# Products of constants on TensorE in the waits of a one-core, four-layer kernel

## The chip, the cores and the metric

One core of a Trainium2 chip runs the whole program. The metric is the device time of one execution in microseconds, as a median of several executions. Three executions of the kernel before took 864.92, 860.31 and 864.62 us, so its median is 864.62 us.

## The reference

The input is `x` of 8 batches by 256 tokens by 128 features, and a context `ctx_1024` of the same shape. Four layers are added to `x` one after the other, each on a layer norm of the running sum:

```
x = x + _L0_xattn_ref(_layernorm(x, axis=-1), ctx_1024, ctx_1024, mask_BxS2_bk0, ...)
x = x + _L0_ffn_ref(_layernorm(x, axis=-1), L0_ffn_w_gate, L0_ffn_w_up, L0_ffn_w_down)
x = x + _L1_xattn_ref(_layernorm(x, axis=-1), ctx_1024, ctx_1024, L1_xattn_igate_w, ...)
x = x + _L1_ffn_ref(_layernorm(x, axis=-1), L1_ffn_router_w, L1_ffn_router_b, ...)
```

The first is attention with 16 heads of 8 features over the context, under a mask of keys. The second is a dense layer (gate, up, down) whose activations are quantised to 16 bits by one scale for each whole tensor and whose weights are quantised to 4 bits. The third is an mLSTM cell (8 heads of 16 features, gates from `x` and the context, a causal decay matrix). The fourth is a router that picks 2 of 4 experts for each token, and each expert is self-attention over the tokens that picked it.

## The kernel before

The kernel is written engine by engine. A `Block` holds one instruction stream for each engine, and a block ends when every engine has drained. Within a block the engines wait for each other by semaphores. So the order of the work on an engine is the order in which the code issues it, and a block ends with its slowest engine.

**The blocks, in order.** `prepare` loads the inputs, builds the constants (among them `ident`, a 128 by 128 identity in float32, and `ident_b`, the same in bfloat16) and makes the first norm. `attention("a")` is the first layer. `ffn` has two blocks: in the first (L1236 on) VectorE finishes the norm, TensorE transposes the 16 normalised tiles (L1276), and one scale for the whole tensor is made. `scale_tensor` (L1190) is TensorE's part of that: it transposes a column of maxima, so that VectorE can reduce it. VectorE then rounds the transposed activations (L1253, L1256), and the block ends. The second block of `ffn` (L1295) makes the gate and up products (L1311, 24 of them, each of 128 by 512 outputs in float32), their copies (ScalarE, L1339), the rounding steps, and the down products (L1326). `mlstm` has a set-up block (L1513): gate sums (L1610), norm, transposes of the tiles (L1619), a chain of VectorE steps on the gates (L1538 to L1567), a transpose of the running maxima (L1627), and a trip of the gate rows through DRAM (L1636, waited for by SyncE at the block's end). The block after it loads these rows (L1675) and then runs the 8 batches: exponents (L1695 to L1699), scores (L1708, L1709), values (L1721). `norm_block` (L597) is the norm before the experts, with 16 transposes on TensorE (L626). `attention("e")` is the expert layer.

**Attention** runs `N` units (a batch, or a batch and an expert) through software-pipelined steps `u`. A step has 8 slots `s`. In step `u` TensorE multiplies keys by queries for unit `u` (`by_key`, L845), the by-query scores for the row maxima of unit `u + 2` (`by_query`, L860), values of `u` (L885), and projects keys and queries for unit `u + 4` (`project_kq`, L833 and L834) and values for `u + 3` (`project_v`, L824). The steps from -4 to -1 only fill the pipeline. In steps -2 and -1 there is no `by_key` yet, and TensorE makes products of `ident_b` in its place already (`idle_product`, L869, 64 rows by 256 columns). In step -3 each attention does extra work (`cfg.extra.tensor`): in the first one transposes of weights, in the expert one the router, `Router.tensor`: four products of the router weights (L1912), four transposes (L1917), and, after some 4 us of VectorE work that picks the experts, two transposes of the mask (L1921). The mask then goes through VectorE (L2006) and SyncE's queue into the rows that `by_query` reads. `project_kq` of step -3 waits for ScalarE's copy of the values (L961) that `project_v` made just before.

Of the kernel before, what the change touches and what calls it, by code (L numbers as in the profile page):

```python
# [25 lines left out]
P = 128  # L26
B, S, D = 8, 256, 128
KT = S // P
NT = B * KT
# [205 lines left out]
def wait_units(eng, s, per, u, extra=0):  # L235

    if isinstance(u, int):
        value = per * u + extra
        if value > 0:
            eng.wait_ge(s, value)  # L240
    else:
        eng.wait_ge(s, u * per + extra)
# [303 lines left out]
HALF = NT // 2  # L546
# [25 lines left out]
        v.tensor_scalar(out, src, t.moments[:, n, 0:1], t.rstd[:, n:n + 1], ALU.subtract, ALU.mult).then_inc(v_done, 1)  # L572


def norm_vector(v, t, v_done, p_done, dst=None, stats=(0, 1), between=None):

    for h in stats:
        norm_stats(v, t, v_done, h, h * NORM_HALF)
    if between:
        between()  # L580
    for h in range(2):
        norm_apply(v, t, v_done, p_done, h, dst)
# [9 lines left out]
def norm_block(nc, t, name, dst):  # L592

    filled, v_zeros = t.sem(f"{name}_filled"), t.sem(f"{name}_v_zeros")
    v_done, p_done, pe_done = t.ln3_done, t.ln3_pow, t.sem(f"{name}_T")
    sc = t.ps_sc[:, :, :].rearrange("p a n -> p (a n)")
    with nc.Block() as block:  # L597
        @block.vector
        def _(v):
            norm_vector(v, t, v_done, p_done, stats=(1,))  # L600
            v.wait_ge(pe_done, 2)
            v.tensor_copy(dst[:, 1024:2048], sc[:, 1024:2048])

        @block.gpsimd
        def _(pool):
            norm_gpsimd(pool, t, v_done, p_done, (1,))
            pool.wait_ge(p_done, 2)
            under_q = fills(t)[0]
            fill(pool, under_q, filled, 0)
            pool.wait_ge(filled, 1)  # L610
            pool.wait_ge(v_zeros, 1)
            fill_ones(pool, t, filled, 1)

        @block.scalar
        def _(act):
            fill_k(act, t)
            behind_v = t.va[:, :, :, :, :, :].rearrange("p b k h s q -> p (b k h s q)")
            act.activation(behind_v, t.zero[:, 0:1].to_broadcast(list(behind_v.shape)), ACT.Copy).then_inc(v_zeros, 1)
            act.wait_ge(pe_done, 1)
            act.activation(dst[:, 0:1024], sc[:, 0:1024], ACT.Copy)  # L620

        @block.tensor
        def _(pe):
            for n in range(NT):
                pe.wait_ge(v_done, NORM_STEPS - NT + n + 1)
                mm = pe.transpose(sc[:, n * P:(n + 1) * P], t.xn[:, n, :], t.ident[:, :])  # L626
                if n % 8 == 7:
                    mm.then_inc(pe_done, 1)

# [47 lines left out]
def attention(nc, t, nm, n_units, cfg):  # L679
# [24 lines left out]
    columns = lambda j, at, n: slice(j * HS + at, j * HS + at + n)  # L704
# [66 lines left out]
    with nc.Block() as block:  # L771
        @block.tensor
        def _(pe):
            def step(u, j):
# [52 lines left out]

                def project_kq():
                    w = cfg.weight(u + 4, j)
                    wait_units(pe, v_out, 1, u + 4)  # L830
                    if not cfg.static_batches and j == 0:
                        wait_group(pe, xb_in, u + 4)
                    pe.matmul(pj_k, t.wk[:, w, :], cfg.src_kv(u + 4), start=True, stop=True)  # L833
                    pe.matmul(pj_q, t.wq[:, w, :], cfg.src_q(u + 4), start=True, stop=True).then_inc(proj_qk, 1)  # L834
# [349 lines left out]
def scale_tensor(pe, t, q, src, n, m=0):  # L1184


    pe.wait_ge(q.v_done, n)
    cols = src.shape[1]
    for c in range(cols):
        mm = pe.matmul(t.ps_pj[:, c * P:(c + 1) * P], src[:, c:c + 1].to_broadcast([P, P]), t.ident[:, :],  # L1190
                       start=True, stop=True)
    mm.then_inc(q.pe_done, 1)
# [19 lines left out]
def ffn(nc, t):  # L1212
# [8 lines left out]
    with ExitStack() as c:  # L1221
# [14 lines left out]
        with nc.Block() as block:  # L1236
            @block.vector
            def _(v):
                xn = t.xn[:, :, :].rearrange("p n d -> p (n d)")
                norm_stats(v, t, q.v_done, 1, NORM_HALF + HALF)  # L1240
                v.tensor_reduce(peak[:, 0:1], xn[:, 0:TOK // 2], AX_X, ALU.max, apply_absolute_value=True)
                norm_apply(v, t, q.v_done, p_done, 1)
                v.wait_ge(q.v_done, NORM_STEPS)
                v.tensor_reduce(peak[:, 1:2], xn[:, TOK // 2:TOK], AX_X, ALU.max, apply_absolute_value=True
                                ).then_inc(q.v_done, 1)
                v.wait_ge(q.v_done, NORM_STEPS + 1)
                v.tensor_reduce(peak[:, 2:3], peak[:, 0:2], AX_X, ALU.max).then_inc(q.v_done, 1)
                scale_vector(v, t, q, X_Q, N_MAX)
                n = N_MAX + SCALE_STEPS
                for half in range(2):  # L1250
                    cols = slice(1024 * half, 1024 * (half + 1))
                    v.wait_ge(x_T, half + 1)
                    v.tensor_scalar(t.xnT[:, cols], sc[:, cols], inv[:, X_Q:X_Q + 1], MAGIC, ALU.mult, ALU.add  # L1253
                                    ).then_inc(q.v_done, 1)
                v.wait_ge(q.v_done, n + 2)
                v.tensor_scalar(t.xnT[:, :], t.xnT[:, :], MAGIC, scale[:, X_Q:X_Q + 1], ALU.subtract, ALU.mult)  # L1256

            @block.gpsimd
            def _(pool):
                pool.memset(t.row_fill[:, :], 0.0).then_inc(row_fill, 1)  # L1260
                pool.wait_ge(row_fill, 1)
                pool.memset(t.row_fill[0:2 * 3, :], BF16_ONES)
                norm_gpsimd(pool, t, q.v_done, p_done, (1,), 2 * NORM_HALF + HALF)

            @block.scalar
            def _(act):
                for home in t.mk:
                    words = home.bitcast(F32)
                    act.activation(words, t.zero[:, 0:1].to_broadcast(list(words.shape)), ACT.Copy).then_inc(mk_zero, 1)

            @block.tensor
            def _(pe):
                for n in range(NT):
                    if n >= HALF:
                        pe.wait_ge(q.v_done, NORM_STEPS - NT + n + 1)
                    mm = pe.transpose(sc[:, n * P:(n + 1) * P], t.xn[:, n, :], t.ident[:, :])  # L1276
                    if n % 8 == 7:
                        mm.then_inc(x_T, 1)
                scale_tensor(pe, t, q, peak[:, 2:3], N_MAX)

# [175 lines left out]
def mlstm(nc, t):  # L1458
# [15 lines left out]
    with ExitStack() as c:  # L1474
# [38 lines left out]
        with nc.Block() as block:  # L1513
# [90 lines left out]
            @block.tensor  # L1604
            def _(pe):
                def gate_sums(n):

                    for ty, dst in ((1, f_ps), (0, i_ps)):
                        for j in range(GRP):
                            mm = pe.matmul(dst[j * QUAD:(j + 1) * QUAD, :], t.gw[:, n, ty, :],  # L1610
                                           (t.ctxT if n else t.xnT)[:, j * PAIR:(j + 1) * PAIR],
                                           start=(n == 1), stop=(n == 0))
                    return mm

                gate_sums(1)
                gate_sums(2)
                for n in range(NT):
                    pe.wait_ge(n_done, NORM_STEPS - NT + n + 1)
                    mm = pe.transpose(sc[:, n * P:(n + 1) * P], xp[:, n * D:(n + 1) * D], t.ident[:, :])  # L1619
                    if n % 8 == 7:  # L1620
                        mm.then_inc(x_T, 1)
                pe.wait_ge(xT_act, 1)
                pe.wait_ge(xT_dve, 1)
                gate_sums(0).then_inc(gate_ps, 1)
                pe.wait_ge(g_dve, 9)
                for n in range(2 * KT):
                    mm = pe.transpose(t.ps_pj[:, n * P:(n + 1) * P], cs[:, n * P:(n + 1) * P], t.ident[:, :])  # L1627
                mm.then_inc(top_T, 1)

            @block.sync  # L1630
            def _(sp):
# [244 lines left out]
def router(nc, t, ctx):  # L1876
# [31 lines left out]
    class Router:  # L1908
        @staticmethod
        def tensor(pe):  # L1910
            for j in range(GRP):
                mm = pe.matmul(t.ps_av[j * QUAD:(j + 1) * QUAD, :], t.rw[:, :], t.xnT[:, j * QTOK:(j + 1) * QTOK],  # L1912
                               start=True, stop=True)
            mm.then_inc(pe_done, 1)
            pe.wait_ge(a_done, 1)
            for n in range(QTOK // P):
                mm = pe.transpose(t.ps_av[:, n * P:(n + 1) * P], t.avs[:, n * P:(n + 1) * P], t.ident[:, :])  # L1917
            mm.then_inc(pe_done, 1)
            pe.wait_ge(v_done, 10)
            for k in range(KT):  # L1920
                mm = pe.transpose(mask_ps[:, k * P:(k + 1) * P], mask[:, k, :], t.ident[:, :])  # L1921
            mm.then_inc(pe_done, 1)
# [143 lines left out]
```

## Time and profile before

| | us |
|---|---|
| median of the three runs | 864.62 |
| profiled execution, its own time | 864.84 |
| its span, first to last instruction | 862.9 |
| TensorE matmul busy | 697.2 (81%) |
| VectorE busy | 676.2 (78%) |
| ScalarE busy | 518.0 (60%) |
| GpSimd busy | 244.3 (28%) |

The span lies within the execution's own time, with 1.9 us around it. The page divides the span into 40 slices of 21.6 us each, gives the busy share of each engine in them, and gives the clock that TensorE was granted, as a share of its full 2.4 GHz. The other level is 1.2 GHz, shown as 0.50. Over the whole span the mean granted clock was 0.887. Matmuls are pipelined and their ends are modelled, so the start of the next instruction tells more of a matmul's cost than its own duration.

### The profile page before, as it was taken

The page shows a single profiled execution, that of the slowest core. Times are in us where ns is not written, and L with a number is a line of the kernel's source. Part 1 is how long each engine was busy: PE and PEld are TensorE (multiplying, and loading weights), DVE is VectorE, ACT ScalarE, POOL GpSimd, SP SyncE. Part 2 cuts the span into 40 slices and gives each one's busy share as a digit, 9 for nine tenths or more (in the row PEclk, how much of TensorE's full clock was granted, in tenths as well). Part 3 has the DMA queues.
Part 4 walks back from the last instruction along what each step waited for, and adds up shares of the span by engine and source line. Part 5 has one row for each costly group of instructions (what it writes and reads, how often), then busy time and mean ns, then how long its engine had stood idle before and what let it go on. Part 6 is the DMA issues. An engine that isn't in the chain of part 4 may idle for free.

```text
span 862.9 us, 20111 instructions
## 1 busy us (share of the span) xinstructions
PE 697.2 (81%) x7169; PEld 372.4 (43%) x7169; DVE 676.2 (78%) x1417; ACT 518.0 (60%) x667; POOL 244.3 (28%) x236
## 2 busy tenths in 40 slices
PE   3499999949106468836989999999999999999996
PEld 2334444424006156613445444454454444544443
DVE  7677888355997948884688889889888888898861
ACT  3205676745652434432367777777777777777775
POOL 4242336200000003353252423424324234234200
PEclk9657999968657769955699999999999999999998
DMA  6122221005300222001222222222222222222200
GB/s 191 37 57 58 70 54 31 3 0 95 52 0 1 55 78 60 4 1 40 59 63 69 58 64 68 65 62 63 62 69 63 56 72 64 58 72 61 70 3 7
DMA packets 89153, 45.65 MB, mean 53 GB/s; under 512 B 12744, under 2 KB 87048, under 8 KB 89098
## 3 DMA queue, kind: packets, MB, share of 16 engines
q1 hardware_dynamic: 89098, 44.93, 20.8%
q8 instruction: 34, 0.56, 0.3%
q14 instruction: 21, 0.17, 0.1%
HBM read 4.30 MB, written 1.84 MB: 7 GB/s over the span
## 4 chain that ended last, share of the span: by engine, by line
PE 31%; DVE 11%; issue 6%; SPq 3%; ACT 2%; DMA 1%; DVEq 1%; POOL 0%; ACTq 0%
PE ps_av L885 10%; DVE row_max L1017 8%; PE ps_sc L845 7%; PE ps_mx L860 4%; PE ps_pj L833 2%; SPq L1130 2%; PE ps_pj L810 2%; PE ps_pj L834 2%; DVE rden L1035 1%; PE ps_pj L824 1%; DMA region<-unit_work 1%; DVE attn_o L1043 1%; DVE max_split L1027 1%; ACT prob L1005 1%; PE ps_pj L783 1%
## 5 line engine op out<-in xcount | busy, mean ns | idle before, releaser
L1017 DVE TENSOR_REDUCE row_max<-ps_mx 128x2 f32<-128x512 f32 x640 | 405.1, 682 | 68.3 <-PE ps_mx L860 65.1
L1005 ACT ACTIVATE prob<-ps_sc 128x1024 f32<-128x1024 f32 x320 | 322.2, 1024 | 61.9 <-PE ps_sc L845 55.2
L860 PE MATMUL ps_mx<-region 62*128 62x256 bf16 x1280 | 229.5, 284 | 19.2 <-DVE row_max L1017 13.1
L845 PE MATMUL ps_sc<-region 64*128 64x256 bf16 x1280 | 216.2, 274 | 0.4 <-ACT prob L1005 0.4
L885 PE MATMUL ps_av<-prob,v_aug 128*32 128x256 f32 x2560 | 173.4, 385 | 2.8 <-ACT prob L1005 2.3
L1102 POOL TENSOR_TENSOR unit_work<-unit_work,zero_col 128x512 bf16<-128x512 f32 x40 | 41.6, 1040 | 343.7 <-ACT unit_work L981 343.7
L845 PEld LDWEIGHTS ps_sc<-region 64*128 64x128 bf16 x1280 | 92.8, 94 | 93.2 <-issue 74.8
L860 PEld LDWEIGHTS ps_mx<-region 62*128 62x128 bf16 x1280 | 81.3, 96 | 65.9 <-DVE row_max L1017 56.0
L885 PEld LDWEIGHTS ps_av<-prob,v_aug 128*32 128x32 f32 x2560 | 65.6, 109 | 67.2 <-issue 23.6
L1104 POOL TENSOR_TENSOR unit_work<-unit_work 128x512 f32<-128x512 f32 x40 | 47.3, 1184 | 3.1
L957 ACT ACTIVATE attn_oT<-ps_pj 128x256 f32<-128x256 f32 x32 | 12.3, 384 | 59.1 <-PE ps_pj L802 59.1
L1108 POOL TENSOR_TENSOR unit_work<-unit_work 128x512 bf16<-128x512 f32 x40 | 46.7, 1167 | 3.1
L1826 DVE TENSOR_TENSOR region<-ps_mx,region 128x384 f32<-128x384 f32 x64 | 33.4, 546 | 15.7 <-PE ps_mx L1709 14.1
L589 POOL TENSOR_TENSOR norm_rstd<-norm_rstd,minus_half 128x8 f32<-128x8 f32 x8 | 13.5, 1692 | 113.3 <-DVE norm_rstd L562 113.3
L1106 POOL TENSOR_TENSOR unit_work<-unit_work,zero_col 128x512 bf16<-128x512 f32 x40 | 42.0, 1051 | 3.1
L1777 ACT ACTIVATE region<-ps_sc 128x768 f32<-128x768 f32 x32 | 25.2, 811 | 20.5 <-PE ps_sc L1699 17.0
L961 ACT ACTIVATE v_aug<-ps_pj 128x256 f32<-128x256 f32 x40 | 15.2, 379 | 33.6 <-PE ps_pj L824 33.6
L979 ACT ACTIVATE unit_work<-ps_pj,bk_col 128x256 f32<-128x256 f32 x40 | 19.0, 474 | 26.4 <-PE ps_pj L834 24.1
L1190 PE MATMUL ps_pj<-ident,f_peaks 128*128 128x128 f32 x8 | 2.8, 444 | 39.6 <-DVE f_peaks L1431 16.9
L869 PE MATMUL ps_sc<-ident_b 64*128 64x256 bf16 x128 | 34.1, 370 | 0.0
L1035 DVE RECIPROCAL rden<-ps_pj 128x32 f32<-128x32 f32 x40 | 13.5, 339 | 26.1 <-PE ps_pj L795 26.1
L795 PE MATMUL ps_pj<-ident,attn_av 128*128 128x128 f32 x160 | 25.9, 284 | 8.9 <-DVE max_split L1029 3.8
(279 smaller groups left out, 1018.3 us busy)
## 6 DMA issues: line engine op xcount, KB each, us to landing
region<-unit_work SPq DMA_DIRECT2D x528, 64.0 KB, 2.1
prob<-unit_work SPq DMA_DIRECT2D x24, 64.0 KB, 2.4
v_aug<-unit_work SPq DMA_DIRECT2D x24, 64.0 KB, 2.4
region<-max_split SPq DMA_DIRECT2D x80, 8.0 KB
out<-x_normed SPq DMA_DIRECT2D x8, 128.0 KB, 1.8
mlstm_rows<-m_a_parts SPq DMA_DIRECT2D x1, 384.0 KB, 2.4
mlstm_rows<-m_m_parts SPq DMA_DIRECT2D x1, 384.0 KB, 2.3
region<-ctx_tok_T SPq DMA_DIRECT2D x24, 8.0 KB
```

What stands on the lines that cost most here:

```text
L795: mm = pe.transpose(t.ps_pj[:, k * S + half * P:k * S + (half + 1) * P], t.avs[:, half * S + k * P:half * S + (k + 1) * P], t.ident[:, :])
L845: mm = pe.matmul(t.ps_sc[:, s % 2, hl * S:(hl + 1) * S], t.ks[low:low + ROWS, columns(j, at + k * P, P)], t.qs[low:low + ROWS, columns(j, ...
L860: mm = pe.matmul(t.ps_mx[:, half % 2, hl * S:(hl + 1) * S], t.qs[low:low + MAX_ROW, columns(j2, at + qt * P, P)], t.ks[low:low + MAX_ROW, ...
L869: pe.matmul(t.ps_sc[:, s % 2, hl * S:(hl + 1) * S], t.ident_b[low:low + ROWS, :], t.ident_b[low:low + ROWS, :].unsqueeze(1).to_broadcast([ ...
L885: mm = pe.matmul(t.ps_av[hl * QUAD:(hl + 1) * QUAD, g // 2 * S:(g // 2 + 1) * S], v_aug, t.prob[:, s % 4, hl * S:(hl + 1) * S], start=(odd ...
L1005: act.activation(t.prob[:, s % 4, :], t.ps_sc[:, s % 2, :], ACT.Exp).then_inc(prob, 1)
L1017: v.tensor_reduce(t.mx[:, j % 2, o, 2 * pair:2 * pair + 2, qt], t.ps_mx[:, half % 2, :].rearrange("p (h k) -> p h k", h=2), AX_X, ALU.max) ...
L1102: pool.tensor_tensor(part(0), src, zeros, ALU.add).then_inc(split_1, 1)
L1104: pool.tensor_tensor(t.rest[:, :, :], src, part(0), ALU.subtract).then_inc(split_r, 1)
L1106: pool.tensor_tensor(part(1), t.rest[:, :, :], zeros, ALU.add).then_inc(split_2, 1)
L1108: pool.tensor_tensor(part(2), t.rest[:, :, :], part(1), ALU.subtract).then_inc(split_3, 1)
L1826: v.tensor_tensor(cmat[:, h, :], t.ps_mx[:, h % 2, 0:3 * P], dec[:, h // 2 % 2, h % 2, :], ALU.mult).then_inc(prod, 1)
```

## The change

A helper `idle_products` issues `n` matmuls of `ident_b` against `ident_b` repeated to 512 columns, into a PSUM bank that nothing reads at that time. Calls of it are put into five places: `norm_block`, `project_kq` of step -3 of both attentions, the first block of `ffn`, the set-up block of `mlstm`, and the router. Nothing is removed or moved, no wait is added, and the results don't change. The steps with by-query scores get no call.

```diff
+def idle_products(pe, t, n, dst, columns=4 * P):
+
+    for _ in range(n):
+        pe.matmul(dst[:, 0:columns], t.ident_b[:, :],
+                  t.ident_b[:, :].unsqueeze(1).to_broadcast([P, columns // P, P]), start=True, stop=True)
...
@@ norm_block
+            spare = t.ps_mx[:, 1, :]
+            idle_products(pe, t, 3, spare)
             for n in range(NT):
                 pe.wait_ge(v_done, NORM_STEPS - NT + n + 1)
                 mm = pe.transpose(sc[:, n * P:(n + 1) * P], t.xn[:, n, :], t.ident[:, :])
                 if n % 8 == 7:
                     mm.then_inc(pe_done, 1)
+                if n in (HALF - 2, NT - 1):
+                    idle_products(pe, t, 7 if n < HALF else 3, spare)
...
@@ project_kq
+                    if isinstance(u, int) and u == -3:
+                        idle_products(pe, t, 1, t.ps_mx[:, 1, :])
                     wait_units(pe, v_out, 1, u + 4)
...
@@ ffn, first block
                     mm = pe.transpose(sc[:, n * P:(n + 1) * P], t.xn[:, n, :], t.ident[:, :])
                     if n % 8 == 7:
                         mm.then_inc(x_T, 1)
+                        idle_products(pe, t, 6 if n < HALF else 2, t.ps_mx[:, 1, :])
                 scale_tensor(pe, t, q, peak[:, 2:3], N_MAX)
+                idle_products(pe, t, 16, t.ps_mx[:, 1, :])
...
@@ mlstm, set-up block
                 mm.then_inc(top_T, 1)
+                idle_products(pe, t, 16, t.ps_av)
...
@@ Router.tensor
             mm.then_inc(pe_done, 1)
+            idle_products(pe, t, 2, t.ps_mx[:, 1, :])
             pe.wait_ge(a_done, 1)
             for n in range(QTOK // P):
                 mm = pe.transpose(t.ps_av[:, n * P:(n + 1) * P], t.avs[:, n * P:(n + 1) * P], t.ident[:, :])
             mm.then_inc(pe_done, 1)
+            idle_products(pe, t, 15, t.ps_mx[:, 1, :])
             pe.wait_ge(v_done, 10)
```

## Rows read from the trace of the kernel before

**Rows 1.** The page, granted clock in tenths, 40 slices of the span.

```profile
PEclk9657999968657769955699999999999999999998
```

**Rows 2.** Stretches: busy us (instructions) by engine, granted clock, DMA share, GB/s.

```profile
60.00:62.00 2.00, 1.81 (x15) 0.39 (x12) 1.80 (x4) 0.00 (x0) 1.84 (x3) 0.50 0.40 101
...
199.70:199.75 0.05, 0.05 (x1) 0.05 (x1) 0.00 (x0) 0.05 (x1) 0.00 (x0) 0.86 0.70 164
...
288.45:288.50 0.05, 0.00 (x0) 0.00 (x0) 0.05 (x1) 0.00 (x0) 0.00 (x0) 0.60 0.00 0
291.85:291.90 0.05, 0.05 (x8) 0.00 (x0) 0.05 (x1) 0.05 (x1) 0.00 (x0) 0.77 0.00 0
```

**Rows 3.** Instructions by line: ns min/median/max, first and last start in us.

```profile
L444 PE MATMUL ps_sc<-ident,x_normed x16: 272/418/418, 19.6 to 22.5; 128*128 128x128 f32 x16
...
L626 PE MATMUL ps_sc<-ident,x_normed x16: 417/462/475, 382.7 to 389.8; 128*128 128x128 f32 x16
```

**Rows 4.** Timeline of PE, dense layer and a gate sum: start, us, what, idle before.

```profile
180.73 1.94 PE L1276 MATMUL ps_sc<-ident,x_normed 128*128 128x128 f32 x8 [0.78 <-PEq L771]
185.28 2.27 PE L1276 MATMUL ps_sc<-ident,x_normed 128*128 128x128 f32 x8 [2.60 <-DVE x_normed L572]
188.51 0.79 PE L1190 MATMUL ps_pj<-ident,f_peak 128*128 128x128 f32 x2 [0.97 <-DVE f_peak L1247]
194.16 12.01 PE L1311 MATMUL ps_sc<-x_normed_T,w_gate_T 128*128 128x512 f32 x21 [4.85 <-PEq L1236]
...
289.24 3.21 PE L1610 MATMUL ps_mx<-x_normed_T,gate_w_T 128*32 128x512 f32 x16 [1.41 <-DVE x_normed_T L1532]
```

**Rows 5.** Timeline of DVE and ACT around the first gate products.

```profile
192.57 1.29 DVE L1256 TENSOR_SCALAR x_normed_T<-x_normed_T,f_scale 128x2048 f32<-128x2048 f32 x1
...
196.24 0.60 ACT L1339 ACTIVATE region<-ps_sc 128x512 f32<-128x512 f32 x1 [8.40 <-PE ps_sc L1311]
197.94 0.60 ACT L1339 ACTIVATE region<-ps_sc 128x512 f32<-128x512 f32 x1 [1.11 <-PE ps_sc L1311]
...
200.62 0.60 ACT L1339 ACTIVATE region<-ps_sc 128x512 f32<-128x512 f32 x1 [0.38 <-PE ps_sc L1311]
201.48 0.60 ACT L1339 ACTIVATE region<-ps_sc 128x512 f32<-128x512 f32 x1 [0.26 <-PE ps_sc L1311]
```

**Rows 6.** Timeline of PE, mLSTM set-up and its first batch.

```profile
283.91 3.93 PE L1619 MATMUL ps_sc<-ident,region 128*128 128x128 f32 x16
...
301.90 1.11 PE L1627 MATMUL ps_pj<-ident,unit_work 128*128 128x128 f32 x4 [9.45 <-DVE unit_work L1557]
310.49 0.37 PE L1695 MATMUL ps_sc<-region 128*128 128x256 bf16 x1 [7.48 <-DMA region<-mlstm_rows]
...
310.97 0.42 PE L1695 MATMUL ps_sc<-region 128*128 128x256 bf16 x1
311.18 0.31 PE L1696 MATMUL ps_sc<-causal_neg,ident_b 128*128 128x128 bf16 x1
```

**Rows 7.** Instructions by line, SyncE's drain at the set-up block's end.

```profile
L1513 SPq DRAIN  x1: 7/7/7, 308.2 to 308.2; - x1
```

**Rows 8.** Timeline of PE, second half of the norm block's transposes.

```profile
387.98 2.33 PE L626 MATMUL ps_sc<-ident,x_normed 128*128 128x128 f32 x9 [3.22 <-DVE x_normed L572]
```

**Rows 9.** The chain that ended last, expert layer: start, us, what.

```profile
392.32 1.22 PE ps_pj L833 x2
...
394.40 1.91 PE ps_av L1912 x8
...
397.07 1.13 PE ps_av L1917 x4
...
402.45 0.61 PE ps_av L1921 x2
...
434.59 0.63 PE ps_pj L833 x2
```

**Rows 10.** Who waited for whom, 406 to 408 us: total us, times, longest.

```profile
PEld ps_mx L860 <- DMA region<-r_mask_T: 0.3, 1, 0.3
```

## The prediction

> **What bounds the kernel now.** I read the page first. TensorE is the busiest engine, but the change adds work to TensorE and takes none away, so the question is not how busy it is. The row to look at is its granted clock [rows 1]: full from slice 20 on, and well under full in slices 2 to 4, 9 to 15 and 18 to 20. So all that the change can win lies in the first half, where the layers' set-ups are. Then I cut the stretches finely around each change of the clock [rows 2] and laid TensorE's timeline beside them. The reader is to see two things. First, the clock rises late: the gate products begin at 194.16 [rows 4] and the clock rises at 199.7 [rows 2], 5.5 us later; one gate sum begins at 289.24 [rows 4] and it rises at 291.9, 2.6 us later. So a rise lags the work by 2.6 to 5.5 us. Second, it falls soon after thin work: 16 transposes paced by VectorE ran from 283.91 to 287.84 [rows 6] and it fell at 288.5. The change puts products into the waits ahead of three stretches of real TensorE work, so that the lag is paid there.
>
> **One added product.** The kernel before has none of 128 rows by 512 columns. A bf16 product of 256 columns at the half clock has the next one start 0.21 us later (310.97 to 311.18) [rows 6], so one of 512 columns is estimated at 0.427 us, and at 0.22 us at the full clock: the same key projection took 1.22 us at one clock and 0.63 at the other [rows 9].
>
> **Dense layer.** The first 6 products start behind 8 transposes, at 182.67 (180.73 + 1.94), and end at 185.2 even at the half clock; the next transpose waits for VectorE until 185.28 [rows 4]. They cost nothing. The 2 after the last transpose (187.55) end by 188.4, before the scale products at 188.51. The 16 behind the scale products start at 189.3 and may run until VectorE ends the block's work at 193.86 (192.57 + 1.29) [rows 5]: 4.56 us. At the half clock they take 6.83, 2.27 us too long; at the full clock 3.5. With x of them slow, 0.207x must be at most 1.04, so x is at most 5: the clock has to be up by 191.4. What would be late is TensorE's drain, and with it the block's end and the gate products. TensorE now works from 180.73 on nearly without a gap, so by the lags it is up first between 183.3 and 186.2. It may fall again while VectorE paces the transposes, as it did at 288.5, and rise a second time 2.6 to 5.5 us after the products of 187.5, between 190.1 and 193.0. At 193.0 nine would be slow and the block 0.75 us late.
> The gain: the first copy of a gate tile starts at 196.24, the second 1.70 us later, the fourth at 200.62, and from there one each 0.86 us [rows 5]. At the full clock the first product is 0.85 us shorter and the three pitches up to the fourth copy take 2.58 instead of 4.38 us: 0.85 + 1.80 = 2.65. ScalarE's copy lasts 0.60, so TensorE keeps the pace and VectorE follows it. Ends: 2.3 lost to 3.05 won (with half of the scale products' 0.79). I take 2.5, near the upper end, since most of the possible rises come in time.
>
> **mLSTM set-up.** The 16 products start at 303.0 (301.90 + 1.11) [rows 6]. TensorE was done there; the block ended with SyncE's wait for the rows, whose drain is at 308.2 [rows 7]: 5.2 us of room, so at most 8 slow ones (0.207x under 1.68), a rise by 306.5. The lags from 301.90 give 304.5 to 307.4; at 307.4 ten are slow and the block is 0.4 us late. Behind a late drain stand SyncE's loads of the rows, and everything of the first batch. Gain: the first batch starts at 310.49 without the clock, and a lag of at most 5.5 us follows; if TensorE alone set the pace there, half of that would go, 2.7 us. But between the products' end (307.2 to 308.6 by the same lags) and 310.49 TensorE is idle for some 2 to 3 us again, and thin work is what the clock fell after at 288.5. Ends: 1.6 lost to 2.7 won. I take 0.5, nearer to no gain because of that gap.
>
> **Norm and router.** In the norm block 3 products (1.28 us) lie before the first transpose at 382.7, 7 (3.0 us) in the wait of 3.22 us for VectorE's next tile [rows 8], 3 beside VectorE's last copy. That first start is in the second line of [rows 3]. They cost nothing; without that cover they would cost their 0.427 us each. From 391.8 on the chain that ends last runs through TensorE [rows 9]: key and query projection 2.08 (392.32 to 394.40), router 1.91, transposes 1.13, mask transposes 0.61. By the ratio of the key projection (1.22 to 0.63) each halves: 1.0 + 0.95 + 0.5 + 0.25 = 2.7 us. What comes after the mask transposes (values, keys, queries of step -3) shortens too, but that is hidden: the by-query scores already waited for the mask's DMA [rows 10], which depends on VectorE's cast and SyncE's queue. That is late next. The 2 products behind the router (0.85) fit the 0.76 us that ScalarE's copy takes to about 0.1 us. The 15 behind the transposes start at 398.2 and have 4.25 us before the mask's transposes at 402.45: 6.4 at the half clock (2.15 late), 3.3 at the full one; the rise must come by 400.1. By the lags from 382.75 it first comes at 385.4 to 388.3, can fall after the paced transposes, and rises again 2.6 to 5.5 us behind 392.32, at 394.9 to 397.8, before the 15 start. So the least likely gain is 0.75 (the two transposes), the most 2.7. I take 1.6 of the ends -2.15 and 2.7.
>
> **Step -3.** One product (0.43 us) in each attention, ahead of the wait for ScalarE's copy of the values, which hides it: nothing, and 0.43 each if that copy were already there.
>
> **The sum.** 2.5 + 0.5 + 1.6 = 4.6 us off the profiled execution's own time of 864.84 (span 862.9 and 1.9 around it), which is 0.2 above the median shown: **860.2**.
>
> **A rule that speaks against this.** The first line of [rows 3] has 16 transposes at 19.6 to 22.5, of which the median lasts 418 ns and the shortest 272. Transposes at a granted 0.50 last 417 at the least (L626), so the clock rose during them, though the granted clock's row there reads full from the start, and only transposes ran on TensorE ahead of it. The Trainium skill (TensorE: Matmul & The Clock Gate, Part 4: PE-mode transpose) says that the full clock doesn't engage for transposes, as they don't count as busy in the same way; these rows disagree.
>
> **The rivals.**
> *Full clock throughout.* It rises early in each stage and never falls before the work: 3.05 + 2.7 + 2.7 = 8.45, 856.4. For it: the second batch of products is long. Against it: the fall at 288.5 and the idle gap before 310.49.
> *Lost in the gaps.* The clock falls in each gap before the real work, only the router's transposes gain: 0.75, 864.1. For it: the gap ahead of the first batch. Against: in the dense layer the gap is short (at most 1.4 us, from 192.8 to 194.16).
> *Transposes raise no clock.* Then in the dense layer the rise lags the scale products at 188.51: 191.1 to 194.0; at 194.0 eleven are slow and the block is 1.2 us late, 0.45 more than in the forecast's worst rise: 1.2 of the 4.6 gone at the most, 861.4. It is the skill's rule above as a mechanism here.
> *Slower: the products raise no clock in time.* They are of an identity, mostly zeros, and the products of `ident_b` in steps -2 and -1 did not raise it: 60 to 62 us shows TensorE busy 1.81 of 2 us at 0.50 [rows 2]. Those use 64 rows, these 128, which is why I give it little. Then all run at 0.427: 2.27 + 1.6 + 2.15 = 6.0 late, 870.9. It decides from a rise later than 191.4, 306.5 and 400.1.
>
> **How the numbers follow.** Forecast 0.55 (own range 858.5 to 862.0), full clock 0.20, lost in the gaps 0.13, transposes 0.05, slower 0.07. Half a per cent, 4.3 us, is about what a measurement here can tell from no change; the bound is 860.3, and the forecast lies under it by a little, so 0.32 of its 0.55 counts as faster. Faster 0.32 + 0.20 = 0.52; same 0.23 + 0.13 + 0.05 = 0.41; slower 0.07. The lag of stages that are not touched can come out otherwise as well: 2.6 instead of 5.5 us at the head of a stretch of TensorE work is worth up to 1.4. So the range is 856.0 to 864.3. It takes in the full-clock case and the lost one, and leaves out the slower case and the tails.
>
> **What would show it.** Dense layer: clock 1.00 at 194 us and the second copy of a gate tile 0.86 us behind the first, no drain of TensorE later than VectorE's. mLSTM: TensorE's drain done ahead of SyncE's, and the clock at the first exponent. Router: the mask transposes waiting for VectorE, not for products; the key projection at 0.63 or 1.22. Wrong it would be if products still run when VectorE is ready, or if the clock is at 0.50 when the gate products start.

## The result, and the profile after

The changed kernel takes **858.29 us** (median of 19 runs, 855.82 to 860.46) against 862.6 for the kernel before in the same comparison (19 runs, 858.6 to 866.63): **0.9953 of it, 95% interval 0.9937 to 0.9968**. That is 4.3 us, at the bound of half a per cent that the prediction gave for what can be told from no change, and 1.9 us under the predicted 860.2. It lies inside the stated range (856.0 to 864.3) and 0.2 us under the forecast's own range (858.5 to 862.0). The profiled execution has a span of 856.7 us, 6.2 less than before's 862.9. Some 2 us of the difference between 6.2 and 4.3 come from before's profiled execution, which lay 2.2 us above the median of its 19 runs.

The page of the changed kernel, granted clock in 40 slices, stands against [rows 1]: slices 3, 4, 9, 10, 15 and 18 to 20 are higher (3 and 4 hold no added product, and the dense layer begins at 180.82 us as against 180.73, so nothing was won there), slice 11 is lower, and nothing moved from slice 21 on, from where (not from 20 on) [rows 1] is full.

```profile
PEclk9668999979557799968799999999999999999998
```

Stretches of the changed kernel around each rise and fall of the clock that matters (columns as in [rows 2]):

```profile
186.55:186.60 0.05, 0.05 (x2) 0.02 (x1) 0.05 (x2) 0.05 (x1) 0.00 (x0) 0.51 0.00 0
...
192.00:194.00 2.00, 0.60 (x4) 0.14 (x2) 1.63 (x3) 0.00 (x0) 0.00 (x0) 1.00 0.00 0
...
302.65:302.70 0.05, 0.05 (x2) 0.00 (x0) 0.05 (x1) 0.00 (x0) 0.00 (x0) 0.97 1.43 553
305.50:307.50 2.00, 0.00 (x0) 0.00 (x0) 0.00 (x0) 0.00 (x0) 1.18 (x2) 1.00 0.07 22
307.50:309.50 2.00, 1.94 (x25) 1.68 (x26) 0.29 (x1) 1.21 (x2) 0.00 (x0) 1.00 0.33 84
...
381.15:381.20 0.05, 0.05 (x2) 0.01 (x1) 0.05 (x2) 0.05 (x1) 0.05 (x1) 0.91 0.00 0
```

The clock now rises at 186.6, ahead of the gate products, where it rose at 199.7 before [rows 2]; at 302.65, and it is still 1.00 at 305.5 to 307.5, a stretch in which TensorE does nothing; and at 381.16, during the added products between the norm block's transposes. TensorE's timeline in the changed kernel (L578 is an added product):

```profile
185.36 2.12 PE L1289 MATMUL ps_sc<-ident,x_normed 128*128 128x128 f32 x8
187.32 0.59 PE L578 MATMUL ps_mx<-ident_b 128*128 128x512 bf16 x2
...
188.92 3.62 PE L578 MATMUL ps_mx<-ident_b 128*128 128x512 bf16 x16
193.94 10.54 PE L1326 MATMUL ps_sc<-x_normed_T,w_gate_T 128*128 128x512 f32 x24 [1.40 <-PEq L1249]
...
298.99 1.11 PE L1642 MATMUL ps_pj<-ident,unit_work 128*128 128x128 f32 x4 [9.44 <-DVE unit_work L1572]
299.89 4.99 PE L578 MATMUL ps_av<-ident_b 128*128 128x512 bf16 x16
307.54 0.27 PE L1711 MATMUL ps_sc<-region 128*128 128x256 bf16 x1 [2.66 <-DMA region<-mlstm_rows]
...
387.13 0.70 PE L846 MATMUL ps_pj<-unit_work,wk_T 128*128 128x256 f32 x2 [1.36 <-ACT unit_work L986]
...
390.56 3.40 PE L578 MATMUL ps_mx<-ident_b 128*128 128x512 bf16 x15
396.06 0.39 PE L1939 MATMUL ps_av<-ident,r_mask 128*32 128x128 f32 x2 [2.10 <-DVE r_mask L2020]
...
396.74 0.38 PE L578 MATMUL ps_mx<-ident_b 128*128 128x512 bf16 x1
397.37 0.70 PE L846 MATMUL ps_pj<-unit_work,wk_T 128*128 128x256 f32 x2 [0.26 <-ACT v_aug L974]
```

ScalarE's copies of the gate tiles in the changed kernel, against [rows 5]: the second starts 0.86 us after the first, where it was 1.70.

```profile
195.07 0.60 ACT L1354 ACTIVATE region<-ps_sc 128x512 f32<-128x512 f32 x1 [7.15 <-PE ps_sc L1326]
195.93 0.60 ACT L1354 ACTIVATE region<-ps_sc 128x512 f32<-128x512 f32 x1 [0.26 <-PE ps_sc L1326]
```

**Stage by stage.** I cut every profile at the same events and took the time from one first start to the next, in us. The events are TensorE's, but for the norm block's start (VectorE's first instruction) and end (ScalarE's first copy of the expert layer) and the first split maximum (VectorE). A: first transpose of the dense layer to its first gate product. B: to the first down product. C: to mLSTM's first gate sum. D: the transposes ahead of mLSTM's batches (L1627 before, L1642 after) to its first exponent. E: to the start of the norm block. F: to its end. G: to the router's mask transposes. H: to the first by-query score. I: from there to the first split maximum.

```
               A     B     C     D     E      F     G     H     I
before        13.4  71.4  14.8   8.59  69.56  11.8  10.59  4.33  17.79
after         13.1  68.6  14.8   8.55  67.46  11.7   9.40  4.58  18.05
e0_change     13.1  68.6  13.6   9.33  68.67  11.5   9.38  4.59  18.04
e1_dense      13.1  68.6  14.7   8.60  69.15  11.8  10.58  4.33  17.87
e2_mlstm      13.4  71.6  14.9   8.63  67.45  11.6  10.60  4.32  18.27
e3_router     13.4  71.6  14.9   8.66  69.59  11.5   9.39  4.60  17.86
e4_half_rows  15.8  70.4  14.3  10.31  68.61  11.8  10.58  4.35  18.26
e5_transposes 13.1  68.6  14.6   8.59  68.67  11.7   9.39  4.58  17.86
e6_zeros      13.1  68.6  13.8   9.33  68.80  11.7   9.38  4.60  18.04
e10_gap       13.1  68.6  14.6   8.60  67.45  11.7  10.49  4.70  17.86
e8_mask_act   13.1  68.6  14.7   8.67  67.46  11.5   9.38  5.37  15.32
e9_mask_first 13.1  68.6  14.8   8.68  67.46  11.7   9.38  3.75  18.06
e7_down       13.1  68.8  11.9   8.55  67.45  11.5   9.39  4.59  18.06
e11_all       13.1  68.3  12.0   8.53  67.45  11.5   9.39  3.75  18.06
```

From before to after: A and B 3.06 us less (by the unrounded starts 0.31 and 2.75), E 2.1 less, G and H 0.95 less (1.2 won, 0.25 given back), F 0.15 less. These make up the 6.2 us; the stages without added products move by a few tenths from one execution to the next, and here they cancel.

### The profile page after: what moved, and what is told of

It is laid out like the page before. It is cut to its first block, busy times and chain, and to the rows that moved or that the text cites. A ratio compares the mean times of both kernels' runs of the same rounds, so it can differ in the third digit from the quotient of the medians.

```text
span 856.7 us, 20255 instructions
## 1 busy us (share of the span) xinstructions
PE 706.6 (82%) x7241; PEld 374.6 (44%) x7241; DVE 677.1 (79%) x1417; ACT 517.9 (60%) x667; POOL 244.3 (29%) x236
## 4 chain that ended last, share of the span: by engine, by line
PE 29%; DVE 10%; issue 6%; SPq 5%; ACT 2%; DMA 1%; DVEq 1%; POOL 1%; ACTq 0%
PE ps_av L898 10%; DVE row_max L1030 7%; PE ps_sc L858 7%; SPq L1143 4%; PE ps_mx L873 4%; PE ps_pj L846 2%; PE ps_pj L821 2%; PE ps_pj L847 1%; DVE rden L1048 1%; DMA region<-unit_work 1%; DVE attn_o L1056 1%; PE ps_pj L835 1%; DVE max_split L1040 1%; ACT prob L1018 1%; PE ps_pj L794 1%
## 5 line engine op out<-in xcount | busy, mean ns | idle before, releaser
L873 PE MATMUL ps_mx<-region 62*128 62x256 bf16 x1280 | 227.1, 281 | 22.4 <-DVE row_max L1030 14.7
L821 PE MATMUL ps_pj<-wo_T,attn_oT 128*128 128x128 f32 x160 | 31.7, 314 | 1.1 <-ACT attn_oT L968 0.6
```

Source lines behind the costliest of these rows:

```text
L821: mm = pe.matmul(dst, t.oT[:, k * P:(k + 1) * P], t.wo[:, w, :], start=True, stop=not cfg.static_batches)
L873: mm = pe.matmul(t.ps_mx[:, half % 2, hl * S:(hl + 1) * S], t.qs[low:low + MAX_ROW, columns(j2, at + qt * P, P)], t.ks[low:low + MAX_ROW, ...
```

## The experiments

**The change and its three parts.** My theory: the whole gain is the granted clock, in three places that add up. The rival: one place carries it, and the others are lost to gaps or queues. e0 is the change itself; e1, e2 and e3 leave the calls of `idle_products` in one part each. As e2's diff, the lines that it takes out of the change:

```diff
...
-            idle_products(pe, t, 3, spare)
...
-                    idle_products(pe, t, 7 if n < HALF else 3, spare)
...
-                        idle_products(pe, t, 1, t.ps_mx[:, 1, :])
...
-                        idle_products(pe, t, 6 if n < HALF else 2, t.ps_mx[:, 1, :])
...
-                idle_products(pe, t, 16, t.ps_mx[:, 1, :])
...
-            idle_products(pe, t, 2, t.ps_mx[:, 1, :])
...
-            idle_products(pe, t, 15, t.ps_mx[:, 1, :])
```

e1 keeps the two calls of the dense layer (6 and 2, then 16) instead of mLSTM's, e3 those of the norm block, step -3 and the router.

> The change itself, beside the runs that follow. Theory (the parts add up): gate to down products 68.7 us, first exponent to norm block 67.5, norm block's end to first by-query score 14.0; the parts alone gave 0.38%, 0.35% and 0.12%, so 0.7% to 0.85% here, 6 to 7 us. Rival (the parts take from each other, as the first measurement of 0.47% would have it): 4 us, and some stage is longer than where it stands alone.

> Only the dense layer's products stay (6, 2 and 16). Theory (each stage wins by the clock that its own products bring): from the first gate product to the first down product 68.6 us as with the whole change, against 71.4 before; the clock at 1.00 when the gate products start; mLSTM and router as before. Time 1.5 to 3 us under the kernel before. Rival (the whole change's gain is mostly another draw of the clock's rises in stages that it does not touch): under 1 us, and the gate products no shorter than in some executions of the kernel before.

> Only the 16 products of the mLSTM set-up stay. Theory: the clock is up by 304 to 308 us and, if it lives through the idle gap of some 2.7 us ahead of the first exponent, the stretch from the first exponent to the norm block takes 67.5 us against 69.6: time 0.5 to 2 us under the kernel before. My prediction's step: it falls in the gap in most cases, 0.5 us. Rival (late drain): the rows' loads come later than 2.1 us after the second DRAM write was issued, and the time is up to 0.5 us above.

> Only the products of the norm block, of the router and of step -3 stay. Theory (a new bound): the key and query projection of the first expert unit halves, 1.0 us, and nothing more is won, because the mask's DMA now stands behind the 12 DMAs that SyncE issues for the first unit: from the norm block's end to the first by-query score 14.0 us against 14.95, and TensorE waits 1.5 to 2 us for the mask. Time 0.7 to 1.2 us under the kernel before. Prediction's step: 1.6 us, router products and transposes included.

Measured: e0 858.59 us, 0.9963 of before (0.9943 to 0.9984, 12 runs). e1 860.33, **0.9962** (0.9946 to 0.9977, 12 runs). e2 861.23, **0.9965** (0.9949 to 0.9980, 12 runs). e3 863.56, 0.9988 (0.9971 to 1.0005, 12 runs). So the dense layer alone brings 3.3 us and mLSTM's set-up alone 3.0, the router 1.0 or nothing (the ratios on 864.24; the router's interval takes in 1). The parts sum to 0.85% and the whole gave 0.47 and 0.37%. By its time e0 came out as its rival had it: 4.5 us, not 6 to 7. Why the whole is less than its parts isn't settled: the parts ran on another chip than e0, and the kernel before had medians of 862.6 and 863.1 beside the whole change but 864.24 beside the parts, while the change itself came out at 858.29 and 858.59.

e0's profile differs from after's in one stage: E is 68.7 instead of 67.5, and D 9.3 instead of 8.5. Its products behind the L1642 transposes, TensorE's timeline:

```profile
298.52 6.01 PE L578 MATMUL ps_av<-ident_b 128*128 128x512 bf16 x16
306.94 0.37 PE L1711 MATMUL ps_sc<-region 128*128 128x256 bf16 x1 [2.42 <-DMA region<-mlstm_rows]
```

Stretches of e0:

```profile
303.30:303.40 0.10, 0.10 (x2) 0.06 (x1) 0.00 (x0) 0.00 (x0) 0.00 (x0) 0.75 0.02 0
306.75:306.80 0.05, 0.00 (x0) 0.00 (x0) 0.00 (x0) 0.00 (x0) 0.00 (x0) 0.64 0.18 51
306.90:309.90 3.00, 2.96 (x22) 2.53 (x23) 0.31 (x1) 1.44 (x2) 0.00 (x0) 0.50 0.36 90
...
310.15:310.20 0.05, 0.05 (x4) 0.05 (x2) 0.05 (x1) 0.00 (x0) 0.00 (x0) 0.73 0.07 10
```

And its drains at the set-up block's end, by line (one instruction each; ns, then the start):

```profile
L1528 PEldq DRAIN  x1: 6435/6435/6435, 298.1 to 298.1; - x1
L1528 SPq DRAIN  x1: 7/7/7, 303.9 to 303.9; - x1
```

Here the clock rose at 303.35, when some 11 of the 16 products had run slowly; TensorE's drain ended at 298.1 + 6.4 = 304.5, behind SyncE's at 303.9, and then the clock fell at 306.75 in the idle gap, 0.2 us before the first exponent. The batch got 3.2 us at half the clock. In after the same products took 4.99 instead of 6.01 us, the drain was done ahead of SyncE's, and the clock lived through the gap. In column E of the stage table 67.5 stands for a kept clock (seven profiles of this code or a variant of it), 68.7 to 68.8 for a lost one (e0, e5, e6). In e4 the products brought none, and it rose 3.1 us into the batch.

**What of a product raises the clock.** Three variants of `idle_products`. e4 uses 64 rows and has no products in the norm block, the router and step -3 (those of the dense layer go to `ps_av`, the bank that mLSTM's go to); e5 puts two fp32 transposes of the identity in the place of each product; e6 multiplies zeros.

```diff
-                  t.ident_b[:, :].unsqueeze(1).to_broadcast([P, columns // P, P]), start=True, stop=True)
+                  t.ident_b[0:ROWS, :].unsqueeze(1).to_broadcast([ROWS, columns // P, P]), start=True, stop=True)
...
-    for _ in range(n):
+    for _ in range(2 * n):
+        pe.transpose(dst[:, 0:P], t.ident[:, :], t.ident[:, :])
...
+    none = t.zero[:, 0:1].bitcast(BF16)[:, 0:1]
+        pe.matmul(dst[:, 0:columns], none.to_broadcast([P, P]),
+                  none.to_broadcast([P, columns]), start=True, stop=True)
```

> The products of the dense layer and of the mLSTM set-up on 64 rows instead of 128 (as the products of the by-query steps are), and none in the norm block, the router and step -3. Theory (products on half of the rows bring no clock): the clock stays at 0.50 through the 16 products of both stages, these end late, the gate products start about 15.5 us behind the first transpose instead of 13.1 and the first exponent 1 to 1.6 us later; time 2 to 4 us over the kernel before. Rival (only being busy counts): as the change in these two stages, 5 us under the kernel before.

> Each product is replaced by two transposes of the identity in float32, which take the same 0.43 us at the half clock. Theory from the kernel before's first norm (transposes raise the clock): all stages as in the change, gate to down products 68.7 us, same time. Rival (transposes do not count, the rule of the Trainium skill, TensorE: Matmul & The Clock Gate, Part 4): clock at 0.50, the transposes end late in the dense layer, the mLSTM set-up and the router by 2.3, 1.6 and 2.2 us, and the time is 4 to 6 us over the kernel before.

> The products multiply zeros by zeros, with one element broadcast to 128 by 128 and to 128 by 512, instead of the identity. Theory (what is multiplied does not matter): as the change, gate to down products 68.7 us, same time within 0.2%. Rival (the clock answers to the values): clock at 0.50 at the gate products, 71.4 us, and late blocks as for products that bring no clock, 4 to 6 us over the kernel before.

Measured: e4 865.93, **1.0044** (1.0021 to 1.0067, 10 runs). e5 857.87, **0.9950** (0.9931 to 0.9969, 10 runs). e6 858.52, 0.9950 (0.9929 to 0.9971, 10 runs). e4 is the slower rival of the prediction: TensorE was busy for all of 188 to 194 and the clock stayed at 0.50. A stretch of e4:

```profile
188.00:194.00 6.00, 6.00 (x15) 2.08 (x15) 4.94 (x8) 0.39 (x1) 0.00 (x0) 0.50 0.00 0
```

and its timeline on TensorE:

```profile
189.79 7.00 PE L578 MATMUL ps_av<-ident_b 64*128 64x512 bf16 x16
197.09 5.49 PE L1321 MATMUL ps_sc<-x_normed_T,w_gate_T 128*128 128x512 f32 x8 [0.30 <-PEq L1244]
```

The 16 took 7.0 us (one starts 0.427 us after the other, as the prediction estimated; in after it is 0.216 at the full clock), so the block ended late and A is 2.4 us longer; D is 1.7 longer in the same way. Against e1, which has the same products in the dense layer on 128 rows and whose clock was up before its 16 began, only the rows and the bank differ; in mLSTM's set-up the bank is the same too, and e4's clock stayed at 0.50 there as well. So here the rows decided, not how busy TensorE looks. In e6 products of zeros brought the clock as those of the identity do (it rose at 182.3 us, ahead of the 16). And e5's transposes hold the clock full; a stretch of e5:

```profile
192.00:194.00 2.00, 1.43 (x4) 0.74 (x5) 0.33 (x2) 0.29 (x1) 0.00 (x0) 1.00 0.16 25
```

Its gate products start 13.1 us after the first transpose, as with products, and everything that ran on TensorE in this block ahead of them but the scale products is a transpose; the clock rose at 184.75, ahead of those. By the Trainium skill (TensorE: Matmul & The Clock Gate, Part 4: PE-mode transpose) transposes don't engage the full clock; the runs here differ, and the measurement decides.

**The idle gap ahead of mLSTM's batch.** e10 adds 5 products at the start of the batch's block, ahead of its wait for the rows.

```diff
+                idle_products(pe, t, 5, t.ps_av)
```

> The change, and 5 products more at the start of the block behind the mLSTM set-up, ahead of TensorE's wait for the rows (2 us). Theory (where the first batch does not gain, the clock fell in the idle gap between the 16 products and the first exponent, or rose too late): a rise that comes in time is kept, from the first exponent to the norm block 67.5 us, and 0.5 to 1 us off the change's time on average. Rival (the fall comes from the first batch's own thin work, not from the gap): 68.7 us still turns up and the time is the change's. Cost if the five end late: up to 0.2 us.

Measured: 857.93, 0.9919 (0.9893 to 0.9945, 6 runs), beside a before of 864.17. Its clock rose 2.98 us after the start of the L1642 transposes, the five filled 1.24 us of the gap, and E is 67.5. In e5 the clock rose after the same 3.0 us, but nothing filled the gap: it fell at 307.6, 1.2 us into the batch, and E is 68.7. Stretches of e5:

```profile
306.35:307.55 1.20, 1.17 (x17) 1.15 (x18) 0.00 (x0) 0.41 (x1) 0.00 (x0) 1.00 0.24 62
...
307.65:310.95 3.30, 3.30 (x26) 2.69 (x24) 2.04 (x4) 1.81 (x3) 0.00 (x0) 0.50 0.36 93
```

That pair speaks for the gap as the cause of the loss; it doesn't prove it, since after kept the clock with the gap unfilled. There the rise came at another time: in the five profiles that kept the clock over an unfilled gap (after, e2, e7, e8, e9) it lay 3.3 to 3.7 us behind the start of the transposes of D, in the three that lost it 3.0 (e5), 5.7 (e0) and 6.0 (e6). By the time alone e10 can't be told from the change (857.93 to 858.29 and 858.59). It also showed that the router's gain can fail: its clock fell at 386.65, so its key and query projection and its router ran at half, and G is 10.49 instead of 9.4. Two lines of TensorE's timeline in e10, against 0.70 and 1.06 us in after:

```profile
386.52 1.12 PE L846 MATMUL ps_pj<-unit_work,wk_T 128*128 128x256 f32 x2 [1.36 <-ACT unit_work L986]
...
388.43 1.85 PE L1929 MATMUL ps_av<-x_normed_T,router_w 128*32 128x512 f32 x8
```

**What holds the router's gain back.** In after, the first by-query score waits for the mask's row. After's waits of TensorE:

```profile
PE ps_mx L873 <- DMA region<-r_mask_T: 1.9, 1, 1.9
```

After's queue of SyncE:

```profile
390.29 7.60 SPq L1143 DMA_DIRECT2D region<-unit_work  x12
397.93 0.60 SPq L2037 DMA_DIRECT2D ctx_tok_T<-r_mask_T  x1
398.57 1.15 SPq L1149 DMA_DIRECT2D region<-r_mask_T  x2
```

Twelve issues of 0.6 us each, then the mask's copy, then its row: the row's turn is set by when the twelve start, which follows the key and query projection. VectorE's mask was ready earlier (its cast ended at 396.9). Theory: the queue; rival: VectorE's chain. e9 issues the mask's row ahead of its copy (`sync` keeps the wait for the mask alone):

```diff
                         mask_row()
+                        cfg.extra.sync_copy(sp)
...
+        def sync_copy(sp):
             sp.dma_start(t.expert_mask[:, :], mask_T[:, :]).then_inc(sent, 16)
```

> The change, and SyncE issues the first expert unit's mask row ahead of the mask's copy, which nothing needs before step 0. Theory (the first by-query scores wait for SyncE's queue): from the mask transposes to the first by-query score 3.95 us instead of 4.6, one DMA issue of 0.6 us less; time 0.6 us under the change's. Rival (they wait for the 12 DMAs' landing or for TensorE's own projections): 4.6 us as before.

e8 issues both from ScalarE's queue, in step -3:

```diff
+        def scalar_mask(act, dst, done):
+            act.wait_ge(v_done, 11)
+            act.dma_start(dst, mask_T[0:1, :].unsqueeze(1).to_broadcast([1, H1, S])).then_inc(done, 16)
+            act.dma_start(t.expert_mask[:, :], mask_T[:, :]).then_inc(sent, 16)
...
-            sp.dma_start(t.expert_mask[:, :], mask_T[:, :]).then_inc(sent, 16)
```

> The whole change, and ScalarE's queue issues the first unit's mask row and the mask's copy, which SyncE issued behind its 12 DMAs. Theory (SyncE's queue caps the router stage): the first by-query score comes 0.9 to 1.4 us sooner behind the norm block than with the change alone (14.0 us), time 1 us under it. Rival (the stage is bound by VectorE's choice of experts or by the 12 DMAs themselves, which the scores need too): no change, 14.0 us.

Measured: e9 858.03, 0.9914 (0.9887 to 0.9942, 6 runs, before 864.17); H is 3.75 instead of 4.58, so one issue less in front of the row brought 0.83 us in the stage, in the direction of the queue theory, which had 0.65 (the row's issue began 0.65 us sooner behind the norm block, and its score came 0.2 us sooner behind the issue). The whole time can't be told from the change's. e9's queue of SyncE:

```profile
389.85 7.59 SPq L1147 DMA_DIRECT2D region<-unit_work  x12
397.49 0.57 SPq L1153 DMA_DIRECT2D region<-r_mask_T  x1
```

e8 855.92, 0.9917 (0.9889 to 0.9945, 6 runs, before 864.24), but not for its reason: H is 5.37, worse than after's 4.58. ScalarE's queue needed 1.17 and 0.80 us for its two issues, and the copy of the values stood behind them, in e8's timeline of ScalarE:

```profile
396.19 1.17 ACTq L2041 DMA_DIRECT2D region<-r_mask_T  x1
397.40 0.80 ACTq L2042 DMA_DIRECT2D ctx_tok_T<-r_mask_T  x1
398.24 0.38 ACT L974 ACTIVATE v_aug<-ps_pj 128x256 f32<-128x256 f32 x1 [7.44 <-issue]
```

What its profile wins is I, 15.32 instead of 18.05: its clock rose at 407.75, during step -2. Whether the later issue brings that rise about, or it was a draw of this profile, isn't settled, so I don't build on e8.

**The same idea at a place that the change leaves out.** C stretches over the down products, which start at half the clock in after. e7 adds 60 products behind the third scale and 10 behind the fourth.

```diff
                 scale_tensor(... peaks[:, 2:3], peak_at(2))
+                idle_products(pe, t, 60, t.ps_mx[:, 1, :])
                 scale_tensor(... peaks[:, 3:4], peak_at(3))
+                idle_products(pe, t, 10, t.ps_mx[:, 1, :])
```

> The change, and products in two more waits of the dense layer: 60 behind the third scale's products and 10 behind the fourth's, ahead of the down products, which start at the half clock and wait 3 to 6 us for the other in every profile so far. Theory: clock 1.00 at the first down product, from there to the next gate sums 12 to 12.5 us instead of 13.6 to 14.9, time 1.5 to 2.7 us under the change's. Rival (VectorE's scaling paces the down products): 14.7 us, same time. If the clock is late, up to 1 us lost ahead of the down products.

Measured: 855.8, **0.9915** (0.9885 to 0.9945, 7 runs, of which one took 862.67); C is 11.9 where all kernels without these products have 13.6 to 14.9. So the theory holds in the stage. By the ratio e7 can't be told from e9 and e10, which ran beside the same before (0.9914 and 0.9919). The stretch at the head of the down products, e7:

```profile
261.00:263.00 2.00, 2.00 (x16) 1.64 (x15) 2.00 (x4) 0.19 (x1) 0.00 (x0) 1.00 0.00 0
```

and the changed kernel, where they start at 262.58:

```profile
264.00:266.00 2.00, 2.00 (x11) 2.00 (x11) 2.00 (x4) 0.00 (x0) 0.00 (x0) 0.50 0.00 0
```

**All together.** e11 is the change with e7, e9 and e10.

> The change with the three additions together: products ahead of the down products, 5 ahead of the wait for the rows, the mask row first in SyncE's queue. Theory (their gains lie in different stages and add up): down to gate sums 12.0 us, first exponent to norm block 67.5, mask transposes to first by-query score 3.75; 2.7 + 0.85 + 0.5 to 1 under the change, 4 to 4.5 us, so 1.1% to 1.3% under the kernel before. Rival (a stage won is given back by the draw of the clock behind it): 0.8% to 1.0%, as each addition alone.

Measured: **852.85 us, 0.9880 of before (0.9856 to 0.9905, 6 runs)**, beside a before of 864.27, against 0.9953 for the change: it beats both kernels, and its slowest run (855.38) lies under the change's fastest (855.82). That is the 1.2% of the theory, though the interval's end touches the rival's 1.0%. Its profile has C at 12.0, H at 3.75 and E at 67.5 at once, and its span and mean clock are

```profile
core 0: 850.9 us, clock 0.930
```

## Why the prediction was right and wrong

**The dense layer: right in mechanism, undersized.** Predicted 2.5, measured 3.06 us in after, and 2.9 to 3.4 in every profile that has these products on 128 rows, or transposes in their place. I shaved the term for rises that come late or are lost; in none of these profiles was one. The clock rose at 186.6 in after, 0.4 us later than the window that I had worked out, and didn't fall again behind the paced transposes, so all 16 products ran at the full clock (3.62 us) and ended at 192.5, ahead of VectorE (193.6). The three signs that I had named are there: 1.00 at 194, copies 0.86 apart, no late drain.

**mLSTM's set-up: the step that missed.** I took 0.5 "nearer to no gain because of that gap" of idle ahead of the first batch. The gap is there, 2.66 us, and TensorE did nothing in it, but the clock outlived it in five of the eight profiles that leave the gap unfilled, and e2 alone measured 0.35%, 3.0 us (1.7 to 4.4). I had read one fall, at 288.5 behind paced transposes, as what happens after any thin stretch. What the profiles show is one of two: kept (E 67.5, D 8.5 to 8.7) or lost (E 68.7 to 68.8, and D 0.7 longer where the rise is as late as in e0 and e6). Kept, D and E together took 76.0 us in after, against 78.15 before. Late and lost, they took 78.0 in e0 and 78.1 in e6, so nothing was won; early and lost, 77.3 in e5. E goes by the time that the first batch ran at the half clock (5.3 us before, 3.2 in e0, none in after): in the seven profiles with such a time each us of it cost 0.36 to 0.41 us, less than the half that my upper end took. The price that I feared is real too: e0's TensorE drain ended 0.6 us behind SyncE's.

**Norm and router: oversized.** I took 1.6 and wrote that what comes after the mask's transposes is hidden behind the mask's DMA. I stopped one step short: the same queue also hides the router's products and the transposes, because the row stands behind twelve issues that start with the key and query projection. Only that projection's halving (predicted 1.0) came through: 1.2 in G less 0.25 in H is 0.95. The queue was the later of the two in the kernel before already. Before's queue of SyncE, and below it VectorE's cast of the mask:

```profile
396.42 7.59 SPq L1130 DMA_DIRECT2D region<-unit_work  x12
404.06 0.60 SPq L2019 DMA_DIRECT2D ctx_tok_T<-r_mask_T  x1
```

```profile
403.10 0.41 DVE L2006 CAST r_mask_T<-ps_av 32x256 bf16<-32x256 f32 x1 [0.70 <-PE ps_av L1921]
```

The twelve issues ended at 404.0 and the cast at 403.5. They began 4.56 us behind the norm block's end, and 3.63 in after: 0.93 us, all that G and H won. That the clock would be up by then was right: it rose at 381.16, 3.5 us behind the first transpose (377.69), within the lags, and stayed up behind the paced transposes. In e10 it fell, as I had thought it might.

A second thing took 1.0 us of what was won on VectorE. Its twelve small operations, by line in after:

```profile
L2010 DVE TENSOR_TENSOR r_ahead<-r_prob x12: 174/177/1166, 392.7 to 394.8; 128x16 f32<-128x16 f32 x12
```

and what GpSimd did at that moment, after's timeline:

```profile
392.69 1.16 POOL L1121 TENSOR_TENSOR unit_work<-unit_work 128x512 bf16<-128x512 f32 x1
```

One of the twelve lasts 1166 ns instead of about 180, and GpSimd's operation started 0.04 us before them and lasted 1.16. The twelve took 1.24 us in each profile where the projection ran at half the clock (before, e1, e2, e4, e10) and 2.2 in each where it ran at full (the nine others): with the faster router VectorE's chain runs into GpSimd's. The Trainium skill (SBUF — State Buffer, Terms) says that VectorE and GpSimd share one pair of ports, locked for a whole instruction, and the loser waits; the 1166 ns here agree with it. It didn't set the end in after, since the mask's row stood behind the twelve issues anyway.

**Step -3: right.** In the expert layer its product took 0.38 us in after, and the next projection still waited 0.26 us for ScalarE; in the first attention that projection started 1.70 us behind the values' first product, as before.

**The rivals.** Full clock throughout (856.4) had the dense layer right (3.05), mLSTM nearly where the clock was kept (2.7, measured 2.1), and the router wrong (2.7, measured 0.95). Lost in the gaps (864.1) happened in mLSTM's set-up alone, in some profiles. Slower (870.9) didn't happen; e4 shows how near the slower one is, since its condition, products that raise no clock, is met by half the rows, as 60 to 62 us in [rows 2] had hinted. That transposes raise no clock is refuted by e5.

**The sum.** 4.6 predicted and 4.3 measured lie close by luck, because errors cancel: mLSTM 1.6 and the dense layer 0.6 too low, the router 0.65 too high, and a start from an execution 2.2 us above the later median. From profile to profile the gain is 6.2.

## What to carry to other kernels

Where a set-up leaves TensorE idle and real TensorE work follows, products on all 128 rows in the wait can pay if they end before the engine that ends the wait; on 64 rows they cost time here and raised nothing, so look at the granted clock behind them, not at the busy share. Ahead of counting a shorter step, follow each queue behind it to the last issue in front of the reader: here a mask's row issued behind twelve other DMAs and a copy hid all that the router won beyond its first projection, and swapping the last two issues took 0.83 us off the stage. A faster chain on one engine can run into another engine's work that it used to miss, so read both timelines at the new times.

## What the runs showed of the hardware that I had not expected

The lag from the start of the same work (the transposes of D) to the rise varied from 2.98 us (e10) to 6.0 (e6) between executions of nearly the same code; D and E together differ by 1.3 to 2.1 us between a lost and a kept clock. The clock stayed full through 2.66 us without any TensorE work in after and fell in a gap of 2.42 us in e0. Products of zeros and fp32 transposes brought the clock as products of the identity did (0.9950, 0.9950 and 0.9963 beside the same before); bf16 products on half of the rows did not (1.0044).
